# Two transformer layers on one chip: the slot tables of an interleaved kernel laid out anew

### What is the reference?

```python
# x: 16 sequences x 256 tokens x 128
x = x + attn0(layernorm(x))     # 16 heads of 8, softmax
x = x + moe(layernorm(x))       # all 8 experts of 512, gated by entmax-1.5
x = x + attn1(layernorm(x))     # rotary embedding on q and k, biases
x = x + ffn(layernorm(x))       # silu(x Wg) * (x Wu), then Wd; integer weights
# moe: logits = x Wr + br; gates = entmax_bisect(logits)
#      h = relu(x W1[e] + b1[e]); y = h W2[e] + b2[e]; out = sum_e gates[e] * y
```

### What does the change do?

No operation, size or number of instructions changes in the code; the tables do. The slots of all engines and the banks of nearly all products are new. GpSimd's order is new: `ffn_weights` stands ahead of the experts and not beside the normalisation "1" of stream 1, `w1_lo` 2 stands ahead of `rootM` of stream 0, `w1_lo` 3 to 5 stand later, and `w1_lo` 7 ahead of `rootM` of stream 1. The 42 matmuls of zeros are kept in number and stand elsewhere. The diff cut to its core (the other tables change in the same manner):

```diff
 ...
-    (0,): [1552, 1566, 1580, 1656, 1670, 1702, 1755, 1804, 1840, 1871, 1885, 1925, 1983, 2032, 2046, 2060, 2092, 2145, 2176,
-        2247, 2261, 2280, 2293, 2360, 2409, 2423, 2472, 2486, 2548, 2579, 2629, 2713],
+    (0,): [1553, 1566, 1642, 1656, 1688, 1719, 1768, 1804, 1818, 1849, 1903, 1961, 1975, 1989, 2011, 2060, 2092, 2123, 2155,
+        2208, 2257, 2271, 2289, 2325, 2374, 2405, 2468, 2499, 2531, 2562, 2576, 2642],
 ...
-    (0,): [1, 5, 4, 3, 7, 4, 5, 6, 1, 2, 5, 2, 5, 1, 0, 6, 2, 6, 7, 4, 3, 1, 6, 3, 6, 2, 6, 7, 5, 3, 3, 6],
+    (0,): [5, 4, 3, 6, 5, 3, 1, 7, 5, 3, 6, 5, 0, 1, 5, 0, 5, 6, 0, 5, 6, 3, 7, 3, 2, 5, 2, 3, 0, 1, 3, 7],
 ...
 APPLY_AT = {
     ('0', 0): [217, 227],
-    ('0', 1): [345, 355],
+    ('0', 1): [351, 382],
     ('M', 0): [1474, 1484],
-    ('M', 1): [2075, 2173],
-    ('1', 0): [2925, 2935],
+    ('M', 1): [2240, 2290],
+    ('1', 0): [2916, 2929],
     ('1', 1): [4126, 4136],
-    ('F', 0): [5056, 5066],
-    ('F', 1): [5345, 5355],
+    ('F', 0): [5055, 5065],
+    ('F', 1): [5344, 5354],
 }
 ...
-POOL_AT = {('values', 0): 26, ('pack0', 1): 45, ('top', 0): 118, ('root0', 0): 187, ('root0', 1): 309, ('values', 1): 335,
-    ('w1_lo', 0): 564, ('pack1', 0): 613, ('w1_lo', 1): 686, ('top', 1): 735, ('rootM', 0): 1445, ('w1_lo', 2): 1471,
-    ('w1_lo', 3): 1520, ('w1_lo', 4): 1569, ('w1_lo', 5): 1633, ('entmax', 0): 1816, ('w1_lo', 6): 1956, ('rootM', 1): 2046,
-    ('w1_lo', 7): 2072, ('entmax', 1): 2721, ('root1', 0): 2895, ('x2_bias', 0): 2952, ('rope_q', 0): 3195, ('root1', 1): 4087,
-    ('ffn_weights', 0): 4113, ('x2_bias', 1): 4189, ('rope_q', 1): 4268, ('rootF', 0): 5027, ('rootF', 1): 5316}
+POOL_AT = {('values', 1): 26, ('top', 0): 45, ('pack0', 1): 81, ('root0', 0): 187, ('values', 0): 213, ('root0', 1): 316,
+    ('w1_lo', 0): 540, ('w1_lo', 1): 589, ('top', 1): 638, ('ffn_weights', 0): 1102, ('w1_lo', 2): 1178, ('rootM', 0): 1445,
+    ('w1_lo', 3): 1609, ('w1_lo', 4): 1687, ('pack1', 0): 1736, ('entmax', 0): 1809, ('w1_lo', 5): 1936, ('w1_lo', 6): 2060,
+    ('w1_lo', 7): 2162, ('rootM', 1): 2211, ('entmax', 1): 2542, ('root1', 0): 2886, ('rope_q', 0): 3230, ('root1', 1): 4087,
+    ('x2_bias', 1): 4153, ('x2_bias', 0): 4180, ('rope_q', 1): 4268, ('rootF', 0): 5025, ('rootF', 1): 5314}
 ...
-SYNC_AT = {('pack1', 0): 3253, ('store', 0): 5430, ('store', 1): 5560}
-WARM_AT = [35, 39, 48, 56, 65, 74, 82, 91, 100, 108, 117, 126, 134, 143, 247, 251, 300, 480, 544, 591, 599, 640, 645, 808, 1435,
-    1440, 1448, 4110, 4114, 4156, 4161, 4349, 4388, 4455, 5292, 5296, 5461, 5528, 5532, 5559, 5563, 5572]
-WARM_BANKS = [5, 6, 5, 5, 3, 5, 7, 3, 1, 4, 3, 1, 1, 5, 1, 4, 6, 0, 4, 1, 2, 5, 6, 6, 2, 2, 7, 5, 4, 3, 7, 4, 3, 5, 3, 0, 1, 4, 1,
-    5, 0, 3]
+SYNC_AT = {('pack1', 0): 3372, ('store', 0): 5394, ('store', 1): 5559}
+WARM_AT = [35, 39, 56, 74, 91, 108, 126, 143, 160, 177, 195, 203, 212, 220, 238, 251, 255, 304, 593, 601, 659, 818, 822, 831, 969,
+    1409, 1452, 4013, 4053, 4136, 4165, 4270, 4358, 4471, 4943, 5291, 5374, 5460, 5527, 5531, 5540, 5548]
+WARM_BANKS = [1, 7, 2, 3, 0, 6, 1, 5, 6, 6, 7, 2, 1, 7, 4, 3, 5, 0, 0, 1, 6, 7, 7, 7, 1, 1, 7, 1, 1, 3, 3, 1, 7, 4, 1, 7, 6, 1, 4,
+    2, 4, 7]
```

More of the change, by code:

```diff
@@ L83 @@
 EXPS_AT = {
[4 rows of a table removed]
[4 rows of a table added]
 }
 EXP_BANKS = {
[1 row of a table removed]
[1 row of a table added]
     (0, 1): [4, 0, 4, 0, 2, 0, 4, 6],
[2 rows of a table removed]
[2 rows of a table added]
 }
 VALUES_AT = {
[L98 to L101, removed]
+    (0, 0): [727, 893, 1024, 1122],
+    (0, 1): [1279, 1369, 1513, 1603],
+    (1, 0): [4096, 4309, 4529, 4634],
+    (1, 1): [4805, 5008, 5040, 5077],
 }
 VALUE_BANKS = {
[L105 to L108, removed]
+    (0, 0): [6, 1, 6, 6],
@@ L109 @@
+    (0, 1): [5, 4, 1, 2],
+    (1, 0): [4, 6, 6, 6],
+    (1, 1): [6, 5, 3, 6],
 }
 HIDDEN_AT = {
[4 rows of a table removed]
[4 rows of a table added]
 }
 HIDDEN_BANKS = {
-    (0,): [1, 5, 4, 3, 7, 4, 5, 6, 1, 2, 5, 2, 5, 1, 0, 6, 2, 6, 7, 4, 3, 1, 6, 3, 6, 2, 6, 7, 5, 3, 3, 6],
-    (1,): [0, 3, 1, 4, 3, 0, 5, 7, 0, 7, 5, 2, 2, 3, 7, 3, 7, 6, 3, 2, 0, 1, 1, 0, 4, 2, 4, 2, 4, 2, 6, 1],
+    (0,): [5, 4, 3, 6, 5, 3, 1, 7, 5, 3, 6, 5, 0, 1, 5, 0, 5, 6, 0, 5, 6, 3, 7, 3, 2, 5, 2, 3, 0, 1, 3, 7],
+    (1,): [5, 1, 3, 5, 1, 7, 6, 2, 0, 7, 4, 0, 7, 4, 4, 0, 7, 2, 6, 4, 5, 7, 6, 3, 5, 4, 5, 1, 6, 6, 7, 6],
@@ L121 @@
 }
 RESULTS_AT = {
[4 rows of a table removed]
[4 rows of a table added]
 }
 RESULT_BANKS = {
-    (0,): [7, 3, 4, 0, 4, 1, 0, 5],
-    (1,): [4, 6, 1, 5, 3, 3, 1, 0],
-}
-SINGLE_AT = {('P0xa', 0): 232, ('P0xb', 0): 242, ('P0k', 0): 263, ('P0q', 0): 282, ('P0v', 0): 304, ('k00', 0): 337,
[14 rows of a table removed]
-SINGLE_BANKS = {('P0xa', 0): 7, ('P0xb', 0): 3, ('P0k', 0): 5, ('P0q', 0): 0, ('P0v', 0): 3, ('k00', 0): 6, ('q00', 0): 5,
[12 rows of a table removed]
+    (0,): [2, 7, 4, 1, 1, 6, 4, 0],
+    (1,): [4, 3, 5, 0, 2, 3, 1, 0],
+}
+SINGLE_AT = {('P0xa', 0): 232, ('P0xb', 0): 242, ('P0k', 0): 264, ('P0q', 0): 286, ('P0v', 0): 308, ('k00', 0): 343,
[14 rows of a table added]
@@ L165 @@
+SINGLE_BANKS = {('P0xa', 0): 7, ('P0xb', 0): 1, ('P0k', 0): 6, ('P0q', 0): 7, ('P0v', 0): 3, ('k00', 0): 1, ('q00', 0): 0,
[12 rows of a table added]
 MAXIMA_AT = {
[4 rows of a table removed]
[4 rows of a table added]
 }
 PROBS_AT = {
[4 rows of a table removed]
[4 rows of a table added]
 }
 HEADS_AT = {
[L180 to L183, removed]
+    (0, 0): [772, 939, 1081, 1166],
+    (0, 1): [1324, 1414, 1602, 1648],
+    (1, 0): [4141, 4368, 4573, 4679],
+    (1, 1): [4871, 5071, 5087, 5122],
 }
 RELUS_AT = {
[4 rows of a table removed]
[4 rows of a table added]
 }
@@ L193 @@
 GATINGS_AT = {
-    (0,): [2102, 2127, 2153, 2373, 2579, 2642, 2690, 2802],
-    (1,): [3215, 3241, 3266, 3450, 3636, 3785, 3883, 4026],
-}
-SCALAR_AT = {('P0xa', 0): 250, ('P0xb', 0): 260, ('P0k', 0): 296, ('P0q', 0): 313, ('P0v', 0): 339, ('q00', 0): 373,
[4 rows of a table removed]
-    ('Mxa', 1): 2321, ('Mxb', 1): 2328, ('P1xa', 0): 2975, ('P1xb', 0): 2997, ('rope_k', 0): 3206, ('rope_q', 0): 3233,
[5 rows of a table removed]
-VECTOR_AT = {('places', 0, 0): 237, ('places', 0, 1): 245, ('places', 0, 2): 253, ('places', 0, 3): 260, ('places', 0, 4): 302,
[3 rows of a table removed]
-    ('J0b', 0, 0): 1396, ('m03', 1, 0): 1448, ('Mxb', 0, 0): 1548, ('Mxa', 0, 0): 1556, ('Mxa', 0, 1): 1564, ('Mxb', 0, 1): 1572,
-    ('R', 0, 0): 1621, ('O0b', 1, 0): 1714, ('O0b', 1, 1): 1725, ('shift', 0, 0): 1744, ('O0a', 1, 0): 1752, ('O0a', 1, 1): 1781,
-    ('J0a', 1, 0): 1938, ('J0b', 1, 0): 1978, ('Mxb', 1, 0): 2341, ('Mxa', 1, 0): 2349, ('Mxa', 1, 1): 2357, ('Mxb', 1, 1): 2365,
-    ('R', 1, 0): 2526, ('B2', 0, 0): 2552, ('shift', 1, 0): 2600, ('P1k', 0, 0): 3062, ('P1q', 0, 0): 3129, ('P1k', 0, 1): 3145,
-    ('P1q', 0, 1): 3172, ('rope_k', 0, 0): 3188, ('P1v', 0, 0): 3202, ('rope_low', 0, 0): 3287, ('rope_low', 0, 1): 3300,
-    ('B2', 1, 0): 3531, ('m10', 0, 0): 3806, ('m11', 0, 0): 3904, ('m12', 0, 0): 4153, ('P1q', 1, 0): 4230, ('P1q', 1, 1): 4246,
-    ('P1k', 1, 0): 4265, ('P1k', 1, 1): 4280, ('rope_k', 1, 0): 4301, ('rope_low', 1, 0): 4316, ('rope_low', 1, 1): 4337,
[5 rows of a table removed]
@@ L227 @@
-STATS_AT = {('0', 0, 0): 147, ('0', 0, 1): 155, ('0', 1, 0): 268, ('0', 1, 1): 276, ('M', 0, 0): 1404, ('M', 0, 1): 1413,
-    ('M', 1, 0): 1958, ('M', 1, 1): 2014, ('1', 0, 0): 2855, ('1', 0, 1): 2863, ('1', 1, 0): 4047, ('1', 1, 1): 4055,
-    ('F', 0, 0): 4986, ('F', 0, 1): 4994, ('F', 1, 0): 5275, ('F', 1, 1): 5283}
+    (0,): [2121, 2146, 2171, 2269, 2535, 2620, 2718, 2802],
+    (1,): [2956, 3090, 3348, 3446, 3618, 3714, 3920, 4026],
+}
+SCALAR_AT = {('P0xa', 0): 251, ('P0xb', 0): 264, ('P0k', 0): 299, ('P0q', 0): 317, ('P0v', 0): 343, ('q00', 0): 379,
[10 rows of a table added]
@@ new lines @@
+VECTOR_AT = {('places', 0, 0): 237, ('places', 0, 1): 245, ('places', 0, 2): 253, ('places', 0, 3): 260, ('places', 0, 4): 276,
[3 rows of a table added]
+    ('J0b', 0, 0): 1396, ('m03', 1, 0): 1438, ('Mxa', 0, 0): 1543, ('Mxb', 0, 0): 1551, ('Mxb', 0, 1): 1559, ('Mxa', 0, 1): 1567,
+    ('R', 0, 0): 1607, ('O0a', 1, 0): 1732, ('shift', 0, 0): 1739, ('O0a', 1, 1): 1756, ('O0b', 1, 0): 1776, ('O0b', 1, 1): 1803,
+    ('J0b', 1, 0): 1951, ('J0a', 1, 0): 2024, ('Mxa', 1, 0): 2357, ('Mxb', 1, 0): 2366, ('Mxb', 1, 1): 2374, ('Mxa', 1, 1): 2382,
+    ('R', 1, 0): 2446, ('shift', 1, 0): 2468, ('B2', 0, 0): 2486, ('P1q', 0, 0): 3192, ('P1q', 0, 1): 3208,
+    ('rope_low', 0, 0): 3284, ('P1k', 0, 0): 3298, ('P1k', 0, 1): 3314, ('rope_k', 0, 0): 3334, ('rope_low', 0, 1): 3370,
[8 rows of a table added]
@@ L231 @@
+STATS_AT = {('0', 0, 0): 147, ('0', 0, 1): 155, ('0', 1, 0): 268, ('0', 1, 1): 284, ('M', 0, 0): 1405, ('M', 0, 1): 1413,
+    ('M', 1, 0): 2043, ('M', 1, 1): 2079, ('1', 0, 0): 2843, ('1', 0, 1): 2854, ('1', 1, 0): 4047, ('1', 1, 1): 4055,
+    ('F', 0, 0): 4985, ('F', 0, 1): 4993, ('F', 1, 0): 5262, ('F', 1, 1): 5282}
 APPLY_AT = {
     ('0', 0): [217, 227],
```

(28 more changed lines are left out.)

### What did one profiled run look like?

One profiled execution on the slowest core, in us unless ns is written; L12 is line 12 of the kernel. 1 busy time (PEld: TensorE's weight loads), 2 busy tenths in 40 slices (PEclk: granted clock), 3 DMA queues, 4 the chain that ended last, 5 costly groups with the idle time before them and its releaser, 6 DMA issues.

```text
span 147.9 us, 3335 instructions; the slowest of 8 cores (145.1 to 147.9 us)
## 1 busy us (share of the span) xinstructions
PE 139.7 (94%) x1254; PEld 109.5 (74%) x1254; DVE 96.7 (65%) x257; ACT 88.8 (60%) x180; POOL 33.7 (23%) x40
## 2 busy tenths in 40 slices
PE   7999998999499998999999999999989999999986
PEld 2488555565268997999999999999837765665872
DVE  5769999888821547532732691694698799954761
ACT  3068966698656466455375356352872986898440
POOL 8230940000833485000083020000073000010100
PEclk9999999999959999999999999999999999999999
DMA  5699999900000000000000005000000000000011
GB/s 89 111 217 337 361 176 291 346 31 0 2 4 0 0 4 0 0 0 0 4 0 0 4 27 188 0 7 0 0 0 4 0 0 0 4 4 0 0 35 35
DMA packets 4350, 8.45 MB, mean 57 GB/s; under 512 B 368, under 2 KB 2672, under 8 KB 4336
## 3 DMA queue, kind: packets, MB, share of 16 engines
q1 hardware_dynamic: 4336, 8.25, 19.3%
HBM read 6.41 MB, written 0.26 MB: 45 GB/s over the span
## 4 chain that ended last, share of the span: by engine, by line
PE 77%; DVE 15%; ACT 3%; issue 2%; POOL 1%; ACTq 0%
PE pair L645 18%; PE pair L617 9%; DVE top L969 7%; PE pair L605 7%; PE pair L629 6%; PE pair L630 5%; PE pair L633 5%; PE pair L595 4%; PE pair L582 3%; DVE xn L961 3%; PE pair L702 3%; PE pair L684 3%; PE pair L671 3%; PE pair L709 2%; ACT probs L761 2%
## 5 line engine op out<-in xcount | busy, mean ns | idle before, releaser
L761 ACT ACTIVATE hidden<-pair,second 128x256 f32<-128x256 f32 x64 | 28.3, 473 | 24.9 <-PE pair L633 22.6
L969 DVE TENSOR_REDUCE top<-pair 128x4 f32<-128x1024 f32 x32 | 38.1, 1220 | 3.7 <-PE pair L582 3.4
L645 PE MATMUL pair<-w,hidden 128*128 128x128 f32 x256 | 35.0, 275 | 0.0
L761 ACT ACTIVATE probs<-pair 128x1024 f32<-128x1024 f32 x32 | 31.7, 1023 | 5.1 <-PE pair L595 4.8
L645 PEld LDWEIGHTS pair<-w,hidden 128*128 128x128 f32 x256 | 31.9, 191 | 0.2
L629 PE MATMUL pair<-xM_hi,w_hi 128*128 128x256 f32 x64 | 22.2, 348 | 0.0
L630 PE MATMUL pair<-xM_hi,w_lo 128*128 128x256 f32 x64 | 18.3, 286 | 0.0
L633 PE MATMUL pair<-xM_lo,w_hi 128*128 128x256 f32 x64 | 18.3, 286 | 0.0
L617 PE MATMUL pair<-probs,val 128*32 128x256 f32 x256 | 17.6, 399 | 0.6 <-DVE top L969 0.5
L605 PE MATMUL pair<-warm 128*128 128x512 bf16 x42 | 15.3, 467 | 1.1 <-DVE warm L1149 1.0
L983 DVE SCALAR_TENSOR_TENSOR x<-pair,gates,x 128x128 f32<-128x128 f32 x32 | 9.7, 346 | 8.6 <-PE pair L645 8.1
(11 more groups left out here) (118 smaller groups left out, 185.9 us busy)
## 6 DMA issues: line engine op xcount, KB each, us to landing
w<-in_w SPq DMA_DIRECT2D x8, 512.0 KB, 9.5
pack<-qk_parts SPq DMA_DIRECT2D x6, 256.0 KB, 3.3
third<-in_third SPq DMA_DIRECT2D x1, 898.0 KB, 11.2
wgu<-in_wgu SPq DMA_DIRECT2D x1, 384.0 KB, 10.3
first<-in_first SPq DMA_DIRECT2D x1, 256.5 KB, 4.2
x<-in_x SPq DMA_DIRECT2D x2, 128.0 KB, 3.4
out<-x SPq DMA_DIRECT2D x2, 128.0 KB, 1.9
wd<-in_wd SPq DMA_DIRECT2D x1, 192.0 KB, 11.3
```

Of the source, the lines that this page charges most:

```text
L645: last = mm(banks[WORK_BANKS["result", b, e][0]][:, tile * P:(tile + 1) * P], hidden[:, (NCH * b + c) % RING, tile * P:(tile + 1) * P], w2 ...
L761: return nc.scalar.activation(dst, src, func, **kw)
L969: v.tensor_reduce(top[b][:, g, :, columns_of].rearrange("p c j -> p j c"), pair_banks("score", l, b, g, p), AX, ALU.max).then_inc(S["max_d ...
```

### How fast was the old version?

| | before |
|---|---|
| time, median of 2 runs | 151.67 us (151.28 to 152.06) |
| the profiled execution's own time | 149.68 us |
| its span, slowest core (core 7) | 147.9 us |
| spans of cores 0 and 1 | 145.3 and 145.1 us, mean granted clock 1.000 |
| spans of cores 2 to 7 | 146.9 to 147.9 us, mean granted clock 0.988 (core 4: 1.000) |
| PE busy on core 7 | 139.7 us (94%), 1254 matmuls |
| DVE, ACT, POOL busy | 96.7, 88.8, 33.7 us |

### Did it help?

The edit saved 3.0% of the run time.

| | before | after |
|---|---|---|
| median time | 150.38 us (10 runs, 149.35 to 152.64) | 145.52 us (11 runs, 145.24 to 146.24) |
| ratio after to before, 95% interval | | 0.9701, [0.9668, 0.9734] |
| span of the slowest core in the profiled execution | 147.9 us | 143.6 us |
| cores with a mean granted clock below 1.000 | 5 of 8 | 0 of 8 |
| PE busy on that core | 139.7 us (94%) | 137.9 us (96%) |

The change makes the kernel 3.0% faster. The median of before rests on more runs than the 151.67 us that stood ahead of the prediction and is 1.3 us lower. The new kernel also varies less: 1.0 us between its extremes against 3.3 us.

The account below looks back on a forecast made before the run. TensorE was taken to bound the kernel nearly everywhere, 139.7 of 147.9 us busy. Terms of 1.8, 1.7, 0.4 and 0.3 us summed to 4.2 us, cut by a good third to 2.9 us: 148.8 us, range 146.8 to 151.0.

Parts of the forecast that it names:

- the discount: Whole kernel: a good third taken off the summed 4.2 us, which leaves 2.9 us.
- the whole sum: Gains at both "M" normalisations, the clock and normalisation "1" of stream 1: 4.2 us where everything works.
- The wait at "M" of stream 0: Stream 0's "M": the two norm applications fall from 2.50 to 0.68 us, 1.8 us less on the path.
- The clock: TensorE from 40 to 45 us, mean clock 0.66: where the clock then holds, 1.7 us comes back.
- "M" of stream 1: Stream 1's "M": one stretched application pays 0.95 us; of TensorE's 0.64 us idle from 50 to 60 us, 0.4 counted.
- Normalisation "1" of stream 1: Stream 1's "1": with `ffn_weights` moved away from an application that took up to 0.61 us, 0.3 us comes back.
- I take off a good third: Whole kernel: 4.2 us cut to 2.9 for cores losing clock, TensorE's fixed work, and small new waits in attention.
- The base: Whole kernel: the time of before that stood ahead of the prediction, 151.67 us.
- the cut: Whole kernel: the good third taken off the 4.2 us, down to 2.9 us.

### Why was the prediction right about the cause and forecast too small a gain?

The main cause of the measured outcome is that GpSimd's long pieces no longer run beside the two applications of stream 0's "M" normalisation, together with TensorE's clock, which fell behind that wait. With nothing changed in the old kernel but GpSimd's third `w1_lo` piece held back until the applications were done, the time went from 150.18 to 147.13 us, about two thirds of the whole gain (ratio 0.9794 of 0.9701). With the collision put back into the new kernel alone, it went from 145.52 to 148.94 us.

The step that failed is the discount: the forecast added up 4.2 us and then took off a good third, down to 2.9 us. The runs showed the whole sum at the end of the kernel, and 0.3 us more. From the "M" root of stream 0 to the last root, core 7 took 102.13 us before (37.40 to 139.53) and core 1, the slowest after, 97.60 us (37.63 to 135.23), which is 4.5 us less. A core that had kept its clock before took 100.55 us (core 0), so 2.9 us of it are order and 1.6 us are the clock. The steps one by one:

- **The wait at "M" of stream 0, forecast 1.8 us.** Measured 1.9 us: from the root to the first product of the experts 4.61 us before and 2.71 us with the pieces apart, both on cores at full clock there. An application takes 0.34 us alone and 1.28 to 1.30 us beside a `w1_lo` piece of 1.28 us. The Trainium skill, "SBUF — State Buffer", section "Who interferes with whom", says that VectorE in a mode that uses two port pairs and GpSimd exclude each other for a whole instruction, and that the one issued second waits. At "M" the trace agrees: GpSimd's piece had started 0.06 us ahead (38.07 and 38.13 us), and each application lasted as long as the piece beside it, a shorter conversion of 0.83 us included (0.85 us). That VectorE was in this mode no run shows. At normalisation "1" of stream 1 it fits less well: the second application took 0.56 us while GpSimd ran a conversion of 1.18 us.
- **The clock, forecast 1.7 us where it then holds.** The size was right for one loss, 1.56 us: from the root of stream 0 to the root of stream 1 core 7, with the late loss, took 19.13 us (37.40 to 56.53), core 0, without it, 17.57 us (36.23 to 53.80). The sum had one place of loss; there were two, each found on three of eight cores in the profiled execution (at the early place, one of the three shows a hole in its matmuls and no lower clock). A late loss can also last twice as long: in the old kernel with three more matmuls of zeros, one core took 20.31 us between these roots, 2.75 us more than a core that kept its clock. In 7 of 13 further executions of before the slowest core had a mean clock of 0.977, which is the mark of both losses or of such a long one; which of the two it was is not recorded. The Trainium skill, "TensorE: Matmul & The Clock Gate", section "What's actually happening", says that the clock has two levels only, 1.2 and 2.4 GHz, and that the watch on TensorE's activity is not started by the kernel. The trace shows 0.50 and 1.00 as the levels, and identical code that drops on one core and not on the next. Of when the watch starts no run shows anything.
- **The early loss, not forecast.** It cost 1.3 to 1.6 us on the way to the first "M" root: from VectorE's first three `top` reductions in a row, at about 14 us, to this root a core without it took 22.6 us in the old order, one with it 23.9 to 24.2 us. With the new slots and banks of the first attention, none of the 32 profiled cores of four kernels had it; with the old ones it was on 12 of 32 cores of four kernels, with or without extra zeros (3, 5, 2 and 2 of 8). With the wait at "M" cured and the first attention in its new order, plus one more piece of `w1_lo` held back, the time was 146.00 us, against 147.13 us with the wait cured alone.
- **"M" of stream 1, forecast 0.4 us.** 0.6 to 0.7 us: with the eighth piece of `w1_lo` held back behind the first application there, TensorE's idle time of 0.64 us between 50 and 60 us went away, and the rest of the kernel, from the first product to the last root, shortened from 96.06 to 95.36 us. After the change it is 94.9 us; of the further 0.5 us, 0.4 us lie in the experts' stage, whose orders and banks are also new, and were not tried alone.
- **Normalisation "1" of stream 1, forecast 0.3 us.** From its root to the next one 23.85 us before and 23.55 us after, on core 0. In the kernel that took the new first attention but left `ffn_weights` beside this normalisation, it was still 23.85 us. That it is `ffn_weights`, and not the new order of the second attention, no run separates.
- **"I take off a good third", from 4.2 to 2.9 us: the failed step.** It assumed that some core would still lose its clock, that TensorE's fixed work would absorb part, and that new orders would bring new waits. The clock held on every core in all executions of the new kernel whose clocks are listed. Of the 1.9 us of the wait, 1.8 us reached the last root (100.55 us from the "M" root before, 98.77 us with the pieces apart, core 0). Between the two "1" roots the new order takes 0.3 us more (29.91 and 30.25 us on core 0). That is 0.4 us where the cut was 1.3 us.
- **The base.** 151.67 us was the median of two runs of a kernel that spreads over 3.3 us, because it depends on which cores lose their clock and for how long. Ten runs gave 150.38 us. Of the 3.3 us between 148.8 and 145.52 us, 1.3 us is this base, 1.3 us the cut, and 0.7 us what the sum of 4.2 us itself lacked.

What stays open: why the old order of the first attention lets the clock fall. Busy shares do not tell the two orders apart (from 20 to 26 us TensorE was 5.62 us busy on a core of the old order, with extra zeros, that dropped next, and 5.13 us on one of the new order, with three zeros fewer, that did not), and the three extra matmuls of zeros were not the answer. Which part of the new order matters was not tried.

Open as well is a spread that stays after the change. The 14 matmuls of zeros at the start took 4.97 us on core 0 and 6.15 us on core 7 of the kernel before, and core 7 was still 1.2 us behind at the "M" root (37.40 and 36.23 us). After the change the cores reach this root between 36.48 and 37.63 us. So about 1.2 of the 2.6 us between the spans of cores 0 and 7 before are this spread, and the late clock loss is the rest.

### What carries over to other kernels?

Look for VectorE instructions on the path that take a multiple of their usual time, and for the GpSimd instruction that runs beside them: holding back that one instruction by a few microseconds gave about two thirds of what the whole new layout gave. Then look at every core, and not only the slowest: the time is the maximum over eight cores, and here the clock was lost at one place on some cores and at another on others. Curing one place helps only down to the cores that lose at the other (145.3 us in span, against 144.1 us in the kernel that had both cured). A cured wait is worth nearly its length plus the slow clock that follows it, and a discount for "something will eat it" needs a row that shows what.

### What did the runs show of the hardware?

- An application stretched by GpSimd counts as busy time of VectorE (1.28 us instead of 0.34 us), and not as a wait. The list of waits names the stretched instruction, here as 2.2 us of TensorE waiting for `xn`, and not the engine that stretched it.
- GpSimd's pieces are not slowed by the collision: three took 3.72 us, 1.24 us each, beside VectorE, and four took 5.00 us, 1.25 us each, once the applications were done.
- One core can lose its clock twice in a kernel: with three more matmuls of zeros, cores 6 and 7 ran at half clock from about 26 to 29.5 us and again from about 43 to 46.5 us and took 149.0 and 148.9 us, against 145.5 us for the two cores that never lost it.
- A single loss can last twice as long: core 4 of the same kernel ran at half clock from about 39.4 to 46.3 us. Its mean clock, 0.977, is that of cores 6 and 7, so the mean tells how long a core was slow and not how often.
